# The second attention computes 22 rows instead of 24, its third query tile 384 queries wide

## The chip, the cores and the metric

The kernel runs on all 8 cores of one Trainium2 chip. Each core works alone, without any exchange: four cores share one of the two images, and each gives 16 of its 64 rows of output. The metric is the device time in microseconds of the slowest core, as the median of several runs. TensorE (PE) multiplies matrices, VectorE (DVE), ScalarE (ACT) and GpSimd (POOL) work on elements, SyncE (SP) starts most transfers.

## The reference

Four layers on two images of 64 x 64 pixels with 256 channels, all in float32:

- Layer 0: a two-step ("triangle") attention over rows of the image, layer norms and a feed-forward part.
- Layer 1: full attention of all 4096 pixels over 4096 pixels, `gamma * o + x`.
- Layer 2: full attention again, plus a small channel attention: `x + pos_out + chan_out`, with q and k of 16 channels.
- Layer 3: a 3 x 3 convolution gives, for each pixel and each of 9 taps, a vertical and a horizontal offset and a mask. The sample of tap (ky, kx) is taken by bilinear interpolation at row `i + ky + dy` and column `j + kx + dx`, zero outside the image. The 9 samples are multiplied by `dcn_w`, normalised, and passed through relu.

```
py = ii + ky + dy ; y0 = floor(py) ; y1 = y0 + 1      # rows sampled
out = relu(bn(sum_k  sampled[k] @ dcn_w[k]))
```

So a core that gives 16 rows needs layer 2's result for these rows, for one more row on each side (the convolution), and for as far as its offsets reach.

## The kernel before, in words

Stages run one after the other on each core, each in its own block with a barrier behind it: the triangle attention (layer 0), the first attention (`attention1`, all 8 query tiles of 512 pixels), `project2` (layer 2's q, k, v), the second attention over a window of rows (named `window`), then one block with the offset convolution (`sampling`) and the deformable stage (`deformable`, names with `dcn`).

Each core's image is rolled so that its window begins in row 0. The window has `OWN + 2 * HALO` = 16 + 8 = 24 rows. A query tile (`QT` = 512 pixels) holds 8 rows (`TILE_ROWS`), so the window is 3 query tiles. At the image's upper and lower edge the window is shifted inwards (`first_row`).

`attention` (line 863) works on query tiles t and, within each, on MT = 32 blocks k of 128 keys. For each step k:

- PE: the scores of step k+2, `K[:, block] x Q` with 512 queries as columns (L1024), into one of two PSUM banks. Then, for each of SUB = 4 sub-tiles of 128 queries, three products (L1070, L1072, L1074: hi x hi, lo x hi, hi x lo) that add up in PSUM bank j.
- ACT: two exponentials of the scores, `e` in float32 (L1137) and `e_hi` rounded (L1138).
- DVE: `e_lo = e - e_hi` (L1245), which releases the products.

Into the steps of tile t the "units" of tile t+1 are put: 32 maximum units (a 512-column score matmul L1007 and a maximum over it on DVE, L1157; two in each of steps 7 to 22), 4 channel units (L1020, L1179), and two transposes of the maxima (L1014, L1170). The list `unit_at` fixes their steps. At the end of a tile `finish` on DVE (L1197, L1203, L1207) and `odd_products` on ACT (L1099) divide by the sums and add the residual.

SP loads the next tile, and stores the finished one: to `x3`, the rows in order (L1497), and to `corners`, a table in which each pixel's row holds the four pixels that one bilinear sample needs (L1503, four shifted copies, in 12 or 15 transfers). Of the last window tile only the `x3` store is in the attention's block. Its corner stores are issued in the following block (`finish_window`), while GpSimd gathers the rows of `x3` for the convolution with indirect DMAs (L1655). The deformable stage gathers from `corners` (L1844, 9 taps for each of 8 output tiles), blends on ACT and DVE (L1899, L1885), transposes (L1929) and multiplies (L1942).

`clear_rest` (issued at L1972, as the background of the first attention) writes zeros into the rows of `corners` behind the window.

The offset stage counts samples that fall outside the window (`far`). If there is one, `nc.If` runs the general branch after everything: the attention for the remaining query tiles (`rest`) and the deformable stage once more. The profiled execution shows none of its instructions.

Of the kernel before, what the change touches and what calls it, by code (L numbers as in the profile page):

```python
# [27 lines left out]
P = 128  # L28
# [16 lines left out]
HALO = 4  # L45
WINDOW = OWN + 2 * HALO
WINDOW_TILES = WINDOW // TILE_ROWS
assert WINDOW % TILE_ROWS == 0
# [814 lines left out]
def attention(nc, chip, name, tiles, k_dram, q_dram, v_dram, x_dram, scale, gamma, channel, values, store,  # L863
              background=None, preload=None, y=None, y_free=None, affine=None):
# [17 lines left out]
    NU = len(units)  # L882
    Q_AT = 5
# [15 lines left out]
    with ExitStack() as ctx:  # L899
# [52 lines left out]
        def unit_bank(n, t):  # L952

            return FIRST_BANKS[n % len(FIRST_BANKS)] if t == 0 else 6 + n % 2

        with nc.Block() as block:
            @block.sync
            def _(sp):
                def load(t):
                    u, at = t % 2, slice(tiles[t] * QT, (tiles[t] + 1) * QT)  # L960
                    sp.dma_start(q_raw[:, u, :], q_dram[:, at]).then_inc(loaded[u], 16)
                    sp.dma_start(x_in[:, u], x_dram[at, :].rearrange("(j p) c -> p j c", p=P)).then_inc(loaded[u], 16)
                    if channel:
                        sp.dma_start(cvT[:, u, :], values[:, at]).then_inc(loaded[u], 16)
# [25 lines left out]
                sp.wait_ge(y_done, COUNT * SUB)  # L990
# [9 lines left out]
            def _(pe):  # L1000
                def unit(n, t):
                    u, bank = t % 2, unit_bank(n, t)

                    wait(pe, unit_free, n + 1 - len(FIRST_BANKS) if t == 0 else t * NU + n - 1)
# [39 lines left out]
                for t in range(COUNT):  # L1044
                    for k in range(MT):
# [15 lines left out]
                        for j in range(SUB):  # L1061
# [19 lines left out]
            def _(act):  # L1081
                def q_parts(t):
                    u = t % 2
                    act.wait_ge(loaded[u], 16 * LOADS * (t // 2 + 1))
                    for at in (0, D):
                        nc.scalar.activation(Q[at:at + D, u, :], q_raw[:, u, :], ACT.Copy).then_inc(q_hi, 1)
# [38 lines left out]
                for t in range(COUNT):  # L1125
                    for k in range(MT):
# [10 lines left out]
                        nc.scalar.activation(e[:, k % RING, :], psum[:, 4 + k % 2, :], ACT.Exp, scale=scale)  # L1137
                        nc.scalar.activation(e_hi[:, k % RING, :], psum[:, 4 + k % 2, :], ACT.Exp,  # L1138
# [4 lines left out]
            def _(dve):  # L1143
                def q_low(t):
                    u = t % 2
                    dve.wait_ge(q_hi, 2 * t + 2)
                    nc.vector.tensor_tensor(Q[2 * D:3 * D, u, :], q_raw[:, u, :], Q[0:D, u, :].bitcast(F32),
                                            ALU.subtract).then_inc(q_ready, 1)

                def unit(n, t):  # L1150
                    u, bank = t % 2, unit_bank(n, t)
                    dve.wait_ge(unit_done, t * NU + n + 1)
                    if units[n] == "max":
# [4 lines left out]
                        if n == MAXU - 1:  # L1158
                            dve.wait_ge(unit_free, t * NU + MAXU)
# [8 lines left out]
                    elif units[n] == "turn":  # L1168
# [3 lines left out]
                        if h == 1:  # L1172
                            dve.wait_ge(unit_free, (t + 1) * NU)
# [8 lines left out]
                def finish(t):  # L1182
# [5 lines left out]
                    if channel:  # L1188
                        dve.wait_ge(unit_free, (t + 1) * NU)
                    for j in range(0, SUB, 2):  # L1190
# [6 lines left out]
                        nc.vector.reciprocal(inv[:, j:j + 2, None], psum[:, j:j + 2, C:C + 1]).then_inc(inverted, 1)  # L1197
                        dve.wait_ge(inverted, 2 * t + j // 2 + 1)
                        if gamma is not None:
                            nc.vector.tensor_scalar(inv_g[:, j:j + 2], inv[:, j:j + 2], gam[:], None, ALU.mult)  # L1200
# [4 lines left out]
                    for j in range(1, SUB, 2):  # L1205
# [34 lines left out]
                for t in range(COUNT):  # L1240
                    for k in range(MT):
# [3 lines left out]
                        nc.vector.tensor_tensor(e_lo[:, k % RING, :], e[:, k % RING, :],  # L1245
                                                e_hi[:, k % RING, :].bitcast(F32), ALU.subtract).then_inc(split, 1)
                        if k == 0 and t > 0:
                            finish(t - 1)
                        if t < LAST:
                            if k == Q_AT:  # L1250
                                q_low(t + 1)
                            for w in unit_at[k - 1] if k else ():
                                unit(w, t + 1)
# [3 lines left out]
            def _(pool):  # L1257
# [15 lines left out]
                def channel_parts(t):  # L1273
                    u = t % 2
                    pool.wait_ge(loaded[u], 16 * LOADS * (t // 2 + 1))
                    wait(pool, unit_done, (t - 1) * NU)
                    for at in (0, D):
                        nc.gpsimd.tensor_copy(CV[at:at + D, u], cvT[:, u])
                        pool.drain()
                    low(CV[:, u], cvT[:, u], 2 * D).then_inc(cv_ready, 1)  # L1280
# [199 lines left out]
def corner_store(corners, x3, last=None):  # L1480
# [4 lines left out]
    def pieces(t):  # L1485
        found = []
        for h in range(2):
            for dy in range(2):
                first = t * TILE_ROWS + h - dy
                for row, j0, j1 in ([(first, 0, SUB)] if first >= 0 else [(N + first, 0, 1), (first + 2, 1, SUB)]):  # L1490
# [15 lines left out]
    store.count = lambda t: (t < WINDOW_TILES) + (0 if t == last else len(pieces(t)))  # L1506
# [442 lines left out]
def conv_sequence(nc, x, wq, wk, wv1, wv2, wo, w1, b1, w2, b2, g_agg, be_agg, g_out, be_out,  # L1949
# [28 lines left out]
    def layer2(name, tiles, store, y, preload=None, y_free=None):  # L1978
        attention(nc, chip, name, tiles, qkc[D:2 * D], qkc[0:D], v, x2, float(CR) ** -0.5, None, channel, qkc[2 * D:3 * D],
                  store, preload=preload, y=y, y_free=y_free)  # L1980

    with ExitStack() as ctx:
# [91 lines left out]
```

## Time and profile before

| | us |
|---|---|
| median of 3 runs | 1848.6 |
| the three runs | 1848.6, 1849.06, 1842.04 |
| profiled execution | 1849.73 |
| its span, slowest core (5) | 1847.9 |
| fastest core's span (3) | 1827.8 |
| PE busy in the span | 1612.3 (87%) |
| DVE, ACT, POOL busy | 1243.4, 941.0, 706.1 |

The busy shares are means over stages with different limits, so the stage in question has to be read by itself. In the profiled execution the `window` attention's first maximum unit starts at 1410.7 us, its first product at 1445.2 us, and its last tile is done at about 1628 us. The offset stage follows until 1664 us, and the deformable stage fills the rest.

### The profile page before, as it was taken

The numbers are of one execution on the slowest core, as the hardware profiler recorded it, in microseconds if no ns is written. First come the engines' busy times: TensorE is split into PE (matmuls) and PEld (weight loads), VectorE is DVE, ScalarE is ACT, GpSimd is POOL, SyncE is SP. The second block draws the span as 40 slices with busy tenths as digits, with TensorE's granted clock in tenths as the row PEclk, the third lists the DMA queues.
The fourth block names the chain that finished last, engine by engine and source line by source line (L and its number), as shares of the span: only waits on it lengthen the run. The fifth ranks groups of instructions, "written<-read, shape, count | busy, mean of one in ns | idle before, by whom it ended". The sixth has DMA issues, their size and how long they took to land. (4 is left out here: it accounts for less than half of the span.)

```text
span 1847.9 us, 43073 instructions; the slowest of 8 cores (1827.8 to 1847.9 us)
## 1 busy us (share of the span) xinstructions
PE 1612.3 (87%) x17598; PEld 1412.7 (76%) x17598; DVE 1243.4 (67%) x1841; ACT 941.0 (51%) x2162; POOL 706.1 (38%) x276
## 2 busy tenths in 40 slices
PE   6995899999999999569999999999986899955674
PEld 5883688888888889448889889889884799934453
DVE  2337888888988888178667767866446767426554
ACT  4664355555555545354555555555555465623332
POOL 1001998988988988061110110110003300015542
PEclk9997899999999999859999999999986899976888
DMA  3336311211111110146000000000066020258773
GB/s 78 67 65 208 78 26 42 51 35 41 50 36 42 44 39 21 32 137 225 25 25 1 25 25 3 24 25 13 8 172 166 23 60 14 58 142 240 241 253 113
DMA packets 105220, 137.34 MB, mean 74 GB/s; under 512 B 19463, under 2 KB 85785, under 8 KB 105017
## 3 DMA queue, kind: packets, MB, share of 16 engines
q1 hardware_dynamic: 92041, 87.20, 17.5%
q0 software_dynamic: 12976, 47.32, 8.0%
q8 instruction: 142, 2.33, 0.6%
q14 instruction: 61, 0.50, 0.1%
HBM read 87.16 MB, written 47.32 MB: 73 GB/s over the span
## 5 line engine op out<-in xcount | busy, mean ns | idle before, releaser
L830 POOL TENSOR_TENSOR W_pool<-V,v 128x2048 f32<-128x2048 f32 x96 | 491.1, 5184 | 87.1 <-PE psum L563 57.8
L806 DVE TENSOR_TENSOR W<-V,psum 128x2048 f32<-128x2048 f32 x160 | 400.2, 2557 | 6.5 <-ACT v L686 6.5
L1070 PE MATMUL psum<-attention_V_hi,attention_e_hi 128*128 128x258 f32 x1024 | 294.8, 288 | 19.6 <-DVE attention_e_lo L1245 15.6
L1074 PE MATMUL psum<-attention_V_hi,attention_e_lo 128*128 128x258 f32 x1024 | 289.8, 283 | 0.0
L1072 PE MATMUL psum<-attention_V_lo,attention_e_hi 128*128 128x256 f32 x1024 | 288.3, 282 | 0.0
L1137 ACT ACTIVATE attention_e<-psum 128x512 f32<-128x512 f32 x256 | 153.4, 599 | 208.4 <-PE psum L1024 208.2
L1245 DVE TENSOR_TENSOR attention_e_lo<-attention_e,attention_e_hi 128x512 fp32r<-128x512 f32 x256 | 179.6, 708 | 111.4 <-ACT attention_e_hi L1138 111.2
L1070 PEld LDWEIGHTS psum<-attention_V_hi,attention_e_hi 128*128 128x128 f32 x1024 | 194.4, 190 | 34.7 <-DVE attention_e_lo L1245 18.6
L1072 PEld LDWEIGHTS psum<-attention_V_lo,attention_e_hi 128*128 128x128 f32 x1024 | 195.1, 191 | 9.5
L1074 PEld LDWEIGHTS psum<-attention_V_hi,attention_e_lo 128*128 128x128 f32 x1024 | 194.3, 190 | 0.0
L1157 DVE TENSOR_REDUCE attention_tops<-psum 128x1 f32<-128x512 f32 x256 | 163.7, 685 | 34.6 <-PE psum L1007 34.5
L563 PE MATMUL psum<-W,att 128*32 128x256 f32 x2560 | 180.0, 401 | 5.5 <-DVE W L806 5.5
L1288 POOL TENSOR_TENSOR attention_x_in<-attention_x_in,attention_gain_row 128x1024 f32<-128x1024 f32 x8 | 19.6, 2447 | 359.7 <-DMA attention_x_in<-x_dram 359.5
L1138 ACT ACTIVATE attention_e_hi<-psum 128x512 fp32r<-128x512 f32 x256 | 152.2, 595 | 0.0
L563 PEld LDWEIGHTS psum<-W,att 128*32 128x32 f32 x2560 | 129.3, 183 | 23.3 <-issue 13.5
L1942 PE MATMUL psum<-dcn_w,dcn_bT 128*128 128x256 f32 x288 | 94.4, 460 | 31.5 <-issue 19.4
L751 ACT ACTIVATE o<-psum,inverse_sums 128x256 f32<-128x256 f32 x256 | 118.1, 536 | 6.8 <-PE psum L563 6.7
L1885 DVE SCALAR_TENSOR_TENSOR dcn_blend<-dcn_pix,weight,dcn_blend 128x256 f32<-128x256 f32 x216 | 96.9, 506 | 33.1 <-issue 19.6
L563 PE MATMUL psum<-W_pool,att 128*32 128x256 f32 x1536 | 109.0, 389 | 3.7 <-POOL W_pool L830 3.7
L672 ACT ACTIVATE OT<-psum 128x64 f32<-128x64 f32 x128 | 28.8, 225 | 161.5 <-PE psum L576 160.2
L1070 PE MATMUL psum<-window_V_hi,window_e_hi 128*128 128x258 f32 x384 | 110.0, 286 | 0.7 <-DVE window_e_lo L1245 0.4
L1074 PE MATMUL psum<-window_V_hi,window_e_lo 128*128 128x258 f32 x384 | 109.0, 284 | 0.0
(244 smaller groups left out, 3330.3 us busy)
## 6 DMA issues: line engine op xcount, KB each, us to landing
corners_dram<-attention_zeros SPq DMA_DIRECT2D x19, 512.0 KB
e_dram<-S SPq DMA_DIRECT2D x16, 512.0 KB, 5.9
att<-e_dram SPq DMA_DIRECT2D x64, 128.0 KB, 2.9
x_in<-in_x_dram SPq DMA_DIRECT2D x32, 128.0 KB, 2.2
x_in<-in_x_dram SPq DMA_DIRECT2D x64, 64.0 KB, 2.8
x_row<-in_x_dram SPq DMA_DIRECT2D x32, 128.0 KB, 2.1
x_dram<-xn SPq DMA_DIRECT2D x32, 128.0 KB, 2.1
h_dram<-h_out SPq DMA_DIRECT2D x32, 128.0 KB
```

What stands on the lines that cost most here:

```text
L563: m_ = nc.tensor.matmul(psum[32 * q:32 * q + QUAD * HEADS, SUMS[c % 2], g * C:(g + 1) * C], heads[:, :, c * LC + l], slot[:, l, :], start= ...
L751: m_ = nc.scalar.activation(o[:, n % 2, g * C:(g + 1) * C], psum[:, SUMS[n % 2], g * C:(g + 1) * C], ACT.Copy, scale=inverse[:, s, c, g:g ...
L806: nc.vector.tensor_tensor(W[:, w % WS], V2[:, c * LC:(c + 1) * LC, :], psum[:, V1[s % 2], None, a * C:(a + 1) * C].broadcast_to([P, LC, C] ...
L830: nc.gpsimd.tensor_tensor(W_pool[:, w % WP], V2[:, c * LC:(c + 1) * LC, :], v1[:, s % 2, a, None, :].broadcast_to([P, LC, C]), ALU.mult).t ...
L1070: nc.tensor.matmul(psum[:, j, 0:C + 2], e_hi[:, k % RING, part], V_hi[:, k, :], start=first, stop=False)
L1072: nc.tensor.matmul(psum[:, j, 0:C], e_hi[:, k % RING, part], V_lo[:, k, :], start=False, stop=False)
L1074: m = nc.tensor.matmul(psum[:, j, 0:C + 2], e_lo[:, k % RING, part], V_hi[:, k, :], start=False, stop=final)
L1137: nc.scalar.activation(e[:, k % RING, :], psum[:, 4 + k % 2, :], ACT.Exp, scale=scale)
L1138: nc.scalar.activation(e_hi[:, k % RING, :], psum[:, 4 + k % 2, :], ACT.Exp, scale=scale).then_inc(raised, 1)
L1157: nc.vector.tensor_reduce(tops[:, j, c:c + 1], psum[:, bank, :], AX.X, ALU.max).then_inc(unit_free, 1)
L1245: nc.vector.tensor_tensor(e_lo[:, k % RING, :], e[:, k % RING, :], e_hi[:, k % RING, :].bitcast(F32), ALU.subtract).then_inc(split, 1)
L1885: m = nc.vector.scalar_tensor_tensor(out=slot, in0=pix[:, s % 2, t, k * C:(k + 1) * C], scalar=weight[:, s, t, k:k + 1], in1=slot, op0=ALU ...
```

## The change

The window becomes 22 rows (`HALO` 3 instead of 4). It still is three query tiles, but of the third only 6 rows, 384 queries or 3 sub-tiles, are computed. `attention` gets a parameter `last_sub`: for the last tile, loads, casts, scores, exponentials, splits, products, the finish and the stores are cut to 384 columns or 3 sub-tiles, and its units fall from 38 to 29 (24 maximum, 3 channel, 2 turns). The other attentions are called without it and issue what they did. The general branch now computes query tiles 2 to 7 in whole, since tile 2 is only partly there. `clear_rest` clears two rows more (21 transfers instead of 20). The core's own rows, the convolution and the deformable stage are the same, with other starting rows.

```diff
-HALO = 4
+HALO = 3
 WINDOW = OWN + 2 * HALO
-WINDOW_TILES = WINDOW // TILE_ROWS
+WINDOW_TILES = -(-WINDOW // TILE_ROWS)
+WINDOW_LAST = (WINDOW - (WINDOW_TILES - 1) * TILE_ROWS) * N // P
...
+    subs = [SUB] * LAST + [last_sub or SUB]
...
+    last_units = [n for n in range(NU) if units[n] == "turn" or (n // MC if n < MAXU else n - MAXU) < subs[LAST]]
...
+    def unit_place(n, t):
+        return t * NU + units_of(t).index(n)
...
-            return FIRST_BANKS[n % len(FIRST_BANKS)] if t == 0 else 6 + n % 2
+            return FIRST_BANKS[n % len(FIRST_BANKS)] if t == 0 else 6 + units_of(t).index(n) % 2
...
                 def scores(t, k):
-                    nc.tensor.matmul(psum[:, 4 + k % 2, :], K[:, k * P:(k + 1) * P], Q[:, t % 2, :],
+                    at = slice(0, subs[t] * P)
+                    nc.tensor.matmul(psum[:, 4 + k % 2, at], K[:, k * P:(k + 1) * P], Q[:, t % 2, at],
...
                             for w in unit_at[k]:
-                                unit(w, t + 1)
+                                if w in units_of(t + 1):
+                                    unit(w, t + 1)
...
-                        for j in range(SUB):
+                        for j in range(subs[t]):
...
-                        nc.scalar.activation(e[:, k % RING, :], psum[:, 4 + k % 2, :], ACT.Exp, scale=scale)
-                        nc.scalar.activation(e_hi[:, k % RING, :], psum[:, 4 + k % 2, :], ACT.Exp,
+                        at = slice(0, subs[t] * P)
+                        nc.scalar.activation(e[:, k % RING, at], psum[:, 4 + k % 2, at], ACT.Exp, scale=scale)
+                        nc.scalar.activation(e_hi[:, k % RING, at], psum[:, 4 + k % 2, at], ACT.Exp,
...
-                        nc.vector.tensor_tensor(e_lo[:, k % RING, :], e[:, k % RING, :],
-                                                e_hi[:, k % RING, :].bitcast(F32), ALU.subtract).then_inc(split, 1)
+                        at = slice(0, subs[t] * P)
+                        nc.vector.tensor_tensor(e_lo[:, k % RING, at], e[:, k % RING, at],
+                                                e_hi[:, k % RING, at].bitcast(F32), ALU.subtract).then_inc(split, 1)
...
-                    for j in range(0, SUB, 2):
+                    for j in range(0, subs[t], 2):
+                        pair = slice(j, min(j + 2, subs[t]))
...
-                    for j in range(1, SUB, 2):
+                    for j in range(1, subs[t], 2):
                         dve.wait_ge(odd_read, 2 * t + j // 2 + 1)
...
     def store(sp, t, y_slot, sem):
-        if t < WINDOW_TILES:
-            sp.dma_start(x3[t * QT:(t + 1) * QT, :].rearrange("(j p) c -> p j c", p=P), y_slot).then_inc(sem, 16)
+        if x3 is not None:
+            sub = last_sub if t == last else SUB
+            sp.dma_start(x3[t * QT:t * QT + sub * P, :].rearrange("(j p) c -> p j c", p=P), y_slot[:, 0:sub]).then_inc(sem, 16)
...
-        store = corner_store(corners, x3, last)
+        store = corner_store(corners, x3, last, WINDOW_LAST)
         with nc.cleanup_on_exit():
-            layer2("window", range(WINDOW_TILES), store, y, offset_constants)
+            layer2("window", range(WINDOW_TILES), store, y, offset_constants, last_sub=WINDOW_LAST)
...
-                layer2("rest", range(WINDOW_TILES, NT), corner_store(corners, x3), y, y_free=window_done)
+                layer2("rest", range(WINDOW // TILE_ROWS, NT), corner_store(corners, None), y, y_free=window_done)
```

## Rows read from the trace of the kernel before

**Rows 1.** Spans of two cores: us, mean granted TensorE clock.

```profile
core 1: 1830.3 us, clock 0.944
...
core 5: 1847.9 us, clock 0.934
```

**Rows 2.** Busy by stretch: PE, PEld, DVE, ACT, POOL; granted clock, DMA share, GB/s.

```profile
1508.00:1567.00 59.00, 57.44 (x417) 53.60 (x416) 44.59 (x78) 33.61 (x63) 2.47 (x3) 1.00 0.20 57
1567.00:1627.00 60.00, 59.20 (x461) 57.05 (x459) 26.03 (x45) 37.41 (x71) 0.00 (x0) 1.00 0.16 45
...
1632.00:1660.00 28.00, 14.84 (x88) 6.17 (x91) 3.68 (x15) 3.69 (x6) 8.63 (x9) 0.61 0.74 210
```

**Rows 3.** Who waited for whom, 1445 to 1632 us: total, times, longest.

```profile
ACT window_e L1137 <- PE psum L1024: 67.6, 86, 1.1
...
PE psum L1070 <- DVE window_e_lo L1245: 0.4, 1, 0.4
```

**Rows 4.** Timeline, last tile of the second attention: start us, us, engine, line.

```profile
1590.02 0.40 PE L1024 MATMUL psum<-window_Q,window_K 98*128 98x512 f32 x1
...
1590.25 0.28 PE L1070 MATMUL psum<-window_V_hi,window_e_hi 128*128 128x258 f32 x1
...
1590.45 0.60 ACT L1137 ACTIVATE window_e<-psum 128x512 f32<-128x512 f32 x1 [0.56 <-PE psum L1024]
...
1590.95 0.59 ACT L1138 ACTIVATE window_e_hi<-psum 128x512 fp32r<-128x512 f32 x1
...
1591.57 0.69 DVE L1245 TENSOR_TENSOR window_e_lo<-window_e,window_e_hi 128x512 fp32r<-128x512 f32 x1 [0.96 <-ACT window_e_hi L1138]
1591.67 0.40 PE L1024 MATMUL psum<-window_Q,window_K 98*128 98x512 f32 x1
```

**Rows 5.** Groups by form: ScalarE copies from PSUM at two widths.

```profile
L241 ACT ACTIVATE xT<-psum 128x512 f32<-128x512 f32 x32 | 19.1, 597 | 54.1 <-PE psum L202 54.1
...
L1446 ACT ACTIVATE p_xT<-psum 128x256 f32<-128x256 f32 x32 | 12.3, 384 | 17.9 <-PE psum L1415 17.9
```

**Rows 6.** Timeline, middle tile, a step with two maximum units.

```profile
1531.24 0.40 PE L1024 MATMUL psum<-window_Q,window_K 98*128 98x512 f32 x1
...
1531.48 0.63 PE L1007 MATMUL psum<-window_K,window_Q 96*128 96x512 f32 x2
...
1533.36 0.40 PE L1024 MATMUL psum<-window_Q,window_K 98*128 98x512 f32 x1
```

**Rows 7.** Timeline, end of the last tile.

```profile
1625.97 0.17 DVE L1197 RECIPROCAL window_inv<-psum 128x2 f32<-128x2 f32 x1 [2.00 <-PE psum L1074]
...
1627.40 0.75 DVE L1207 TENSOR_TENSOR layer_y<-layer_y,window_x_in 128x256 f32<-128x256 f32 x2
1628.17 0.38 SPq L1497 DMA_DIRECT2D x_dram<-layer_y  x1
```

**Rows 8.** What SP waited for, 1600 to 1700 us: total, times, longest.

```profile
SPq L956 <- DMA x_dram<-layer_y: 3.1, 1, 3.1
```

**Rows 9.** Timeline of SP: corner stores of the last tile.

```profile
1632.79 12.53 SPq L1503 DMA_DIRECT2D corners_dram<-layer_y  x12
```

**Rows 10.** The chain that ended last: start us, us, what.

```profile
1639.70 6.92 DMA off_x_in<-x_dram,off_index
...
1648.47 7.21 PE psum L1686 x36
...
1663.87 0.94 POOL dcn_pix L1844
```

**Rows 11.** Timeline of SP: clearing of corners in the first attention.

```profile
833.00 22.73 SPq L1972 DMA_DIRECT2D corners_dram<-attention_zeros  x20
892.59 0.32 SPq L961 DMA_DIRECT2D attention_q_raw<-fg_dram  x1
```

**Rows 12.** Core 1, gathers of the deformable stage: first and last start.

```profile
L1844 POOL DMA_INDIRECT dcn_pix<-corners_dram,place x72: 933/989/1155, 1668.2 to 1798.7; - x72
```

**Rows 13.** Timeline, second half of the offset convolution.

```profile
1657.39 4.49 PE L1686 MATMUL psum<-off_xT,off_w 128*32 128x512 f32 x36
```

More of the change, by code:

```diff
@@ L882, in attention, with units_of @@
     NU = len(units)
+    last_units = [n for n in range(NU) if units[n] == "turn" or (n // MC if n < MAXU else n - MAXU) < subs[LAST]]
+    def units_of(t):
+        return last_units if t == LAST else range(NU)
+    def unit_place(n, t):
+        return t * NU + units_of(t).index(n)
     Q_AT = 5
@@ L959, in load @@
                 def load(t):
-                    u, at = t % 2, slice(tiles[t] * QT, (tiles[t] + 1) * QT)
-                    sp.dma_start(q_raw[:, u, :], q_dram[:, at]).then_inc(loaded[u], 16)
-                    sp.dma_start(x_in[:, u], x_dram[at, :].rearrange("(j p) c -> p j c", p=P)).then_inc(loaded[u], 16)
+                    u, sub = t % 2, subs[t]
+                    at = slice(tiles[t] * QT, tiles[t] * QT + sub * P)
+                    sp.dma_start(q_raw[:, u, 0:sub * P], q_dram[:, at]).then_inc(loaded[u], 16)
+                    sp.dma_start(x_in[:, u, 0:sub], x_dram[at, :].rearrange("(j p) c -> p j c", p=P)).then_inc(loaded[u], 16)
                     if channel:
-                        sp.dma_start(cvT[:, u, :], values[:, at]).then_inc(loaded[u], 16)
+                        sp.dma_start(cvT[:, u, 0:sub * P], values[:, at]).then_inc(loaded[u], 16)
                 def load_k(c):
@@ L1002, in unit @@
                     u, bank = t % 2, unit_bank(n, t)
-                    wait(pe, unit_free, n + 1 - len(FIRST_BANKS) if t == 0 else t * NU + n - 1)
+                    wait(pe, unit_free, n + 1 - len(FIRST_BANKS) if t == 0 else unit_place(n, t) - 1)
                     if units[n] == "max":
@@ L1084, in q_parts @@
                     act.wait_ge(loaded[u], 16 * LOADS * (t // 2 + 1))
+                    cols = slice(0, subs[t] * P)
                     for at in (0, D):
-                        nc.scalar.activation(Q[at:at + D, u, :], q_raw[:, u, :], ACT.Copy).then_inc(q_hi, 1)
+                        nc.scalar.activation(Q[at:at + D, u, cols], q_raw[:, u, cols], ACT.Copy).then_inc(q_hi, 1)
                 def v_part(p):
@@ L1196, in finish @@
                         wait(dve, odd_read, (t - 1) * 2 + j // 2 + 1)
-                        nc.vector.reciprocal(inv[:, j:j + 2, None], psum[:, j:j + 2, C:C + 1]).then_inc(inverted, 1)
+                        nc.vector.reciprocal(inv[:, pair, None], psum[:, pair, C:C + 1]).then_inc(inverted, 1)
                         dve.wait_ge(inverted, 2 * t + j // 2 + 1)
                         if gamma is not None:
-                            nc.vector.tensor_scalar(inv_g[:, j:j + 2], inv[:, j:j + 2], gam[:], None, ALU.mult)
+                            nc.vector.tensor_scalar(inv_g[:, pair], inv[:, pair], gam[:], None, ALU.mult)
                             dve.drain()
@@ L1204, in finish @@
                                                        in1=x_in[:, u, j, :], op0=ALU.mult, op1=ALU.add).then_inc(y_done, 1)
-                    for j in range(1, SUB, 2):
+                    for j in range(1, subs[t], 2):
                         dve.wait_ge(odd_read, 2 * t + j // 2 + 1)
@@ L1252, in _ @@
                             for w in unit_at[k - 1] if k else ():
-                                unit(w, t + 1)
+                                if w in units_of(t + 1):
+                                    unit(w, t + 1)
                 finish(LAST)
@@ L1477, in _, with corner_store @@
                     nc.vector.tensor_tensor(cqk[:, s, :], psum[:, 4 + s % 2, C:CV], b_m[:, C:CV], ALU.add).then_inc(v_copied, 1)
-def corner_store(corners, x3, last=None):
+def corner_store(corners, x3, last=None, last_sub=SUB):
     def pieces(t):
-        found = []
+        found, sub = [], last_sub if t == last else SUB
         for h in range(2):
@@ L1489, in pieces @@
                 first = t * TILE_ROWS + h - dy
-                for row, j0, j1 in ([(first, 0, SUB)] if first >= 0 else [(N + first, 0, 1), (first + 2, 1, SUB)]):
+                for row, j0, j1 in ([(first, 0, sub)] if first >= 0 else [(N + first, 0, 1), (first + 2, 1, sub)]):
                     for dx, x0, x1, col in ((0, 0, N, 0), (1, 1, N, 0), (1, 0, 1, N - 1)):
@@ L1504, in store_corners @@
                          y_slot[h * N + x0:h * N + x1, j0:j1, :]).then_inc(sem, 16)
-    store.count = lambda t: (t < WINDOW_TILES) + (0 if t == last else len(pieces(t)))
+    store.count = lambda t: (x3 is not None) + (0 if t == last else len(pieces(t)))
     store.corners = store_corners
@@ L1976, in conv_sequence, with layer2 @@
     store_x2.count = lambda t: 1
-    def layer2(name, tiles, store, y, preload=None, y_free=None):
+    def layer2(name, tiles, store, y, preload=None, y_free=None, last_sub=None):
         attention(nc, chip, name, tiles, qkc[D:2 * D], qkc[0:D], v, x2, float(CR) ** -0.5, None, channel, qkc[2 * D:3 * D],
-                  store, preload=preload, y=y, y_free=y_free)
+                  store, preload=preload, y=y, y_free=y_free, last_sub=last_sub)
     with ExitStack() as ctx:
```

24 lines of the change are left out of this document (13 added, 11 removed).

## The prediction

> **What bounds the kernel now.** I read the table of cores first. Core 5 is the slowest, with a span of 1847.9 us, while core 1 needs 1830.3 us [rows 1]. The profiled execution took 1849.7 us, 1.8 us of it outside the span. That is 1.1 us over the median of the three timed runs, 1848.6 us, whose lowest is 1842.0 us.
>
> Then the table by stretch, around the second attention ("window" in the names). Its middle query tile ends near 1567 us and its last one near 1627 us. In both stretches PE is busy all but 1 to 2 us, at a granted clock of 1.00 (the level of 2.4 GHz), while ACT is busy only 33.6 and 37.4 us and DVE 44.6 and 26.0 us [rows 2]. The waits say the same: ACT waits 67.6 us for scores, PE waits 0.4 us for the split probabilities [rows 3]. So a column taken off PE in this attention is time taken off the path, as long as nobody else becomes late. Behind it the path goes over the store of the last tile, the gather of x3, the offset convolution and then the deformable stage, one after the other.
>
> **The last tile, on PE.** One step k of it is one score matmul (512 columns) and twelve products (256 or 258 columns). The score starts at 1590.02, the first product at 1590.25 and the next score at 1591.67 [rows 4]: 0.235 us for the score (rounded rows allow 0.23 to 0.24), 1.42/12 = 0.118 us for a product, 1.65 us for a step. The change leaves nine products and a score of 384 columns. The products save 32 x 3 x 0.118 = 11.3 us. No row shows 384 columns. The nearest are 256 (0.118) and 512 (0.235), so 0.118 to 0.235, and in between 0.176: I take 32 x 0.059 = 1.9 us, bounds 0 and 3.7. Together 13.2 us, a new step of 1.24 us.
>
> The Trainium skill ("TensorE: Matmul & The Clock Gate", Back-to-back issue gap) has N/2.4 + 2.5 ns for an isolated gap and says that real streams of loads and matmuls differ. By it, an estimate, a product would be 110 ns and three of them with a quarter of a score 0.38 us, so 12.3 us for this part instead of 13.2. The rows have 118 ns, so the sum stays with the rows.
>
> **Do ACT, DVE or a latency take over?** In one step ACT's two exponentials start 0.50 us apart and the second lasts 0.59, 1.09 us in all [rows 4]. Even if 384 columns cost as much as 512 that is below 1.24. They should cost less: a 512-wide copy is 597 ns and a 256-wide one 384 ns [rows 5], so about 490 for 384 and near 0.9 us for the pair. DVE's split is 0.69 us at most. PE asks for the split of a step two steps after its score. Score, both exponentials and split take about 0.43 + 1.09 + 0.03 + 0.69 = 2.24 us at the old width, against 2 x 1.24 + 0.18 = 2.66 us. So 0.4 us of cover is left even at the old durations, about 0.9 us with the new ones. Cost: nothing. If the cover failed for a whole tile, the 0.15 us between 1.24 and 1.09 says how close ACT is; nothing in the rows makes it cross.
>
> **The units of the last tile, run during the middle tile.** With two maximum units a step is 1533.36 - 1531.24 = 2.12 us, against 1.65 without them: 0.235 us each, on PE's own time [rows 4, 6]. Eight fewer save 1.9 us. One channel unit of 256 columns goes too, like a product 0.12 us. Sum 2.0 us; below, if DVE set that pace, the eight reductions would be worth at least nothing, so 0 to 2.2 us. The added order of units and banks changes only which of banks 6 and 7 is used. The reciprocal of the odd pair shrinks from two columns to one and I count nothing for it.
>
> **The tail of the last tile.** DVE starts the first reciprocal at 1625.97, when the first two sub-tiles are complete, and the two final additions take 0.75 us from 1627.40 to the store at 1628.17 [rows 7]. The last step's three removed products ran after that first reciprocal, so their 0.35 us, counted above, are not on this path. Instead one of the two additions goes, 0.33 to 0.4 us. The two cancel.
>
> **The stores and the gather.** SP waits 3.1 us for the 512 KB store to x3 [rows 8]. It becomes 384 KB. The bounds are 0 (all latency) and a quarter, 0.8 us; I take 0.4. Then SP issues twelve corner stores in 12.5 us while GpSimd gathers x3, and the gather on the path, issued at 1639.70, takes 6.9 us to land in a stretch with 210 GB/s moving [rows 2, 9, 10]. The corner bytes of the last tile, four shifted copies of 512 KB, fall by a quarter, from 2 MB to 1.5 MB. At most the latency falls to the 3.1 us that SP waited for the undisturbed 512 KB store, which takes 3.8 us away; nothing goes at all, if SP's issues shorten too and keep the queues as full. I take 1.0 us, nearer to nothing because the rate of the corner traffic may stay.
>
> The first attention's clearing of corners gets a 21st store (19.5 blocks of 512 KB become 20.5). Those are issued from 833.0 on, over 22.7 us, long before SP's next duty at about 892 us [rows 11]. Cover of more than 30 us hides one more, about 1.1 us. Without that cover it would cost 1.1.
>
> The deformable stage starts when planning is done and its own instructions don't change. I move it as a block, cost 0, bounds below.
>
> **Sum.** 13.2 + 2.0 + 0.4 + 1.0 = 16.6 us. From the profiled 1849.7 this is 1833.1, from the median 1848.6 it is 1832.0. The lowest of the three runs lies further from the median than the highest, so I forecast 1831.5 us.
>
> **Rivals.**
> 1. *The deformable stage gives part of it back.* From its first gather to the end core 5 needs 1847.9 - 1663.9 = 184.0 us, core 1 only 1830.3 - 1668.2 = 162.1 [rows 1, 10, 12]. The work is the same, so 22 us of difference come from how gathers, clock and cores meet, and the slowest core is the one that counts. For it: gathers load the DMA queues, and a shift of 16 us changes when cores collide. Against: all eight cores shift by the same amount. Price: a third of that spread, 7 us, gives 1839.
> 2. *More than the sum.* The first half of the offset convolution takes 7.2 us and the second 4.5, the same 36 matmuls, with the clock granted at 0.61 over that stretch [rows 2, 10, 13]. If the clock rises earlier, or the corner traffic lets the gather land up to 3.8 us sooner, 4 to 5 us come on top: 1827. The Trainium skill ("TensorE: Matmul & The Clock Gate", What's actually happening) says that the number of matmuls run at the lower clock differs between runs of one kernel; by that this gain may come or go, in a run of either kernel.
> 3. *Slower: the general branch is taken.* The window shrinks from four halo rows to three, so an offset that reaches more than two rows beyond a core's own rows sends that core into the branch that computes query tiles 2 to 7 and the deformable stage again. Its price from rows: a tile is at least 32 steps of 1.65 us, 52.8 us [rows 4], six of them 317, and the stage 184, so beyond 500 us: about 2340 or more. It decides as soon as one sample of one core leaves. Worked out from the reference's arithmetic on its inputs, the vertical offsets have a standard deviation of 0.50 rows and reach -2.26 and +2.21 anywhere; at the cores' edges the nearest sample stays 0.18 of a row inside the new window. With two halo rows 39 samples would be outside; with three, none. This speaks against it, nearly for certain.
> 4. *The change doesn't save what it says*, for example because the step stays at 1.65 us as PE is held by something the waits don't show. Then only units, store and gather are left, 3.4 us: 1845. PE's rows are back to back, which speaks against it.
>
> **How the numbers follow.** Forecast 0.80 (its own range 1826 to 1837), rival 1 0.11, rival 2 0.06, rival 3 0.01, rival 4 0.02. The likeliest case gives 1831.5. The bounds of the unknown terms put the gain between 12 and 21 us, and single runs of before spread over 7 us. The range 1824 to 1840 holds the forecast, most of rival 2 and about two thirds of rival 1. A measurement of this kernel tells about 0.5% (9.2 us) from no change, so faster means below 1839.4: 0.94. That is the forecast, rival 2 and most of rival 1. Same takes the rest of rival 1 and rival 4: 0.05. Slower: 0.01.
>
> **What would show it.** In the last tile a step of 1.24 us (score to score) and still almost no idle PE: if it is 1.3 or more, the width of the score or ACT was mis-sized. Middle tile shorter by 2 us, with steps of 1.65 us from where the units ended. The x3 store's wait between 2.3 and 3.1 us, the gather on the path between 4 and 7. First gather of the deformable stage 16 to 17 us earlier on every core; from there to the end, per core, the same within the spread of before. The forecast is wrong if the gain at that first gather is right but the end isn't, which is rival 1.

## The result, and the profile after

The changed kernel is faster, by about 1.2%. In the comparison that goes with the prediction the ratio of its time to that of the kernel before is 0.9885, 95% interval 0.9843 to 0.9927. Two of its four executions took 1824.2 and 1824.6 us; the two others fell in a second, slower state of the chip and are left out of the ratio. Two more comparisons on other occasions gave 0.9921 (0.9867 to 0.9974) and 0.9852 (0.9747 to 0.9957). So the three ratios put the gain at 15 to 27 us, for a forecast of 17 (1848.6 to 1831.5). The 1824.2 us lie only just inside the stated range of 1824 to 1840, and outside the 1826 to 1837 that the prediction gave its main case.

The profiled execution's slowest core is now core 3, not core 5 [rows 1]. From the table of cores of the changed kernel (span, mean granted clock):

```profile
core 3: 1822.3 us, clock 0.938
...
core 5: 1803.5 us, clock 0.942
```

The same marks can be read on all eight cores of both kernels: SP's store of each finished tile to `x3`, its first corner store of the last tile, the first gather of the deformable stage, the end. As means over the eight cores, with the times between marks:

| from, to | before, us | after, us | difference | forecast |
|---|---|---|---|---|
| first key load of the second attention to the first tile's store | 109.1 | 108.8 | -0.3 | 0 |
| to the middle tile's store | 65.0 | 60.7 | -4.3 | -2.0 |
| to the last tile's store | 53.6 | 40.8 | -12.8 | -13.2 |
| to the first corner store (x3 store landing, barrier) | 4.7 | 3.6 | -1.1 | -0.4 |
| to the first gather of the deformable stage | 30.3 | 28.4 | -1.9 | -1.0 |
| to the end | 171.1 | 167.2 | -3.9 | 0 |

The second attention's start did not move (1403.7 us both times). Up to the first gather the gain is 20.4 us, where the forecast had 16.6. The last line is another matter, below. The column "before" rests on one profile of that kernel.

**The last tile.** Timeline of core 3 of the changed kernel, to be held against [rows 4]:

```profile
1594.58 0.34 PE L1037 MATMUL psum<-window_Q,window_K 98*128 98x384 f32 x1
...
1594.60 0.56 DVE L1264 TENSOR_TENSOR window_e_lo<-window_e,window_e_hi 128x384 fp32r<-128x384 f32 x1 [0.68 <-ACT window_e_hi L1154]
...
1594.95 0.49 ACT L1153 ACTIVATE window_e<-psum 128x384 f32<-128x384 f32 x1 [0.38 <-PE psum L1037]
...
1595.34 0.49 ACT L1154 ACTIVATE window_e_hi<-psum 128x384 fp32r<-128x384 f32 x1
...
1595.83 0.34 PE L1037 MATMUL psum<-window_Q,window_K 98*128 98x384 f32 x1
```

Score to score is 1.25 us, forecast 1.24, and 1.65 before. All ACT operations are shorter (0.49 us a piece) and ACT still waits for each score, by the group's row:

```profile
L1153 ACT ACTIVATE window_e<-psum 128x384 f32<-128x384 f32 x32 | 15.7, 491 | 12.7 <-PE psum L1037 12.7
```

The table by stretch of the same core (columns as in [rows 2]) shows both tiles still bound by PE at the full clock, and the offset stage at a low one:

```profile
1515.00:1575.00 60.00, 58.85 (x438) 55.64 (x437) 39.70 (x70) 34.74 (x67) 1.98 (x3) 1.00 0.19 52
1577.00:1616.00 39.00, 37.45 (x301) 37.24 (x299) 17.12 (x34) 24.92 (x57) 0.00 (x0) 1.00 0.24 62
1621.00:1649.00 28.00, 16.87 (x106) 7.33 (x106) 7.22 (x34) 4.52 (x8) 9.12 (x10) 0.71 0.84 200
```

**Store and gather.** SP's wait for the x3 store is 2.1 us instead of 3.1 [rows 8], and the twelve corner stores need 10.1 us instead of 12.5 [rows 9]. The first fence is SP's wait, the second its timeline:

```profile
SPq L967 <- DMA x_dram<-layer_y: 2.1, 1, 2.1
```

```profile
1616.26 0.38 SPq L1519 DMA_DIRECT2D x_dram<-layer_y  x1
1619.85 10.07 SPq L1525 DMA_DIRECT2D corners_dram<-layer_y  x12
```

In the chain of waits the gather on the path took 3.4 us instead of 6.9, and the two halves of the convolution 6.3 and 4.4 us, where core 5 of the kernel before had 7.2 and 4.5 [rows 10, 13]:

```profile
1626.75 3.41 DMA off_x_in<-x_dram,off_index
...
1633.34 6.28 PE psum L1708 x36
...
1641.40 4.44 PE psum L1708 x36
```

Core 3 is a favourable one; over all cores the gather's mean fell from 6.5 to 4.1 us. The convolution did not change: its first half took 6.5 us as a mean over the cores before and 6.4 after, its second half 4.5 us on every core of both, and the mean granted clock from the first corner store to the first gather of the deformable stage was 0.68 and 0.69.

### The profile page after: what moved, and what is told of

The parts are those of the page before. It is cut to its first block and busy times, and to the rows that moved or that the text cites. A ratio compares the mean times of both kernels' runs of the same rounds, so it can differ in the third digit from the quotient of the medians.

```text
span 1822.3 us, 42853 instructions; the slowest of 8 cores (1803.5 to 1822.3 us)
## 1 busy us (share of the span) xinstructions
PE 1591.1 (87%) x17493; PEld 1393.5 (76%) x17493; DVE 1236.0 (68%) x1831; ACT 933.1 (51%) x2161; POOL 704.2 (39%) x276
## 5 line engine op out<-in xcount | busy, mean ns | idle before, releaser
L1964 PE MATMUL psum<-dcn_w,dcn_bT 128*128 128x256 f32 x288 | 87.4, 431 | 31.2 <-ACT dcn_bT L1940 18.9
L1037 PE MATMUL psum<-attention_Q,attention_K 98*128 98x512 f32 x256 | 103.5, 405 | 2.9 <-ACT attention_e_hi L1154 2.1
L1019 PE MATMUL psum<-attention_K,attention_Q 96*128 96x512 f32 x256 | 88.4, 438 | 16.6 <-DVE attention_Q L1164 12.5
```

Source lines behind the costliest of these rows:

```text
L1964: m = nc.tensor.matmul(psum[:, 4 + s % 2, 0:C], bT[:, n % 2, k, :], w[:, t, k, :], start=(t == 0 and k == 0), stop=(t == TAPS - 1 and k == ...
```

## The experiments

Two accounts of the surplus in the middle tile were to be told apart. Theory A: it comes from ScalarE's wait for the next tile's load, in step 5. Rival B: it comes from the fewer units. The trace of before had the stall in it, but on core 5, the only one I had followed, it was mildest: ScalarE idle for 2.2 us, put down by the table of waits to PE's scores, and PE's clock still at 1.00. This is core 3 of the kernel before, ScalarE's timeline, and the same core by stretch (columns as in [rows 2]):

```profile
1513.53 0.59 ACT L1138 ACTIVATE window_e_hi<-psum 128x512 fp32r<-128x512 f32 x1
1517.09 1.29 ACT L1086 ACTIVATE window_Q<-window_q_raw 32x512 fp32r<-32x512 f32 x2 [2.96 <-DMA window_cvT<-qkc_dram]
```

```profile
1517.00:1519.00 2.00, 0.77 (x7) 0.57 (x5) 0.00 (x0) 1.86 (x4) 1.67 (x3) 1.00 0.58 183
1519.00:1521.00 2.00, 1.10 (x6) 0.79 (x7) 1.45 (x2) 2.00 (x5) 0.80 (x1) 1.00 0.57 125
1521.00:1523.00 2.00, 2.00 (x14) 1.90 (x13) 1.35 (x3) 0.67 (x2) 0.00 (x0) 0.67 0.74 196
1523.00:1525.00 2.00, 2.00 (x11) 2.00 (x11) 0.69 (x1) 0.87 (x2) 0.00 (x0) 0.50 0.56 153
```

After the exponentials of 1513.53, ScalarE goes on to the casts of the next tile's q, and waits 3.0 us for the last of three loads (q, x, channel values), which SP could only issue once the tile before was finished. PE finishes the products it has and then waits until ScalarE has read the next scores and DVE has split them: it is busy 0.77 and 1.10 of two times 2 us. Then its granted clock falls to 0.50, the level of 1.2 GHz, for about 3 us (the 0.67 is a stretch in which the fall comes part of the way through). After the change, on the same core:

```profile
1516.74 0.59 ACT L1154 ACTIVATE window_e_hi<-psum 128x512 fp32r<-128x512 f32 x1
1519.42 1.07 ACT L1101 ACTIVATE window_Q<-window_q_raw 32x384 fp32r<-32x384 f32 x2 [2.08 <-DMA window_cvT<-qkc_dram]
```

```profile
1520.00:1522.00 2.00, 1.32 (x10) 0.96 (x8) 0.37 (x1) 1.98 (x5) 1.49 (x2) 1.00 0.53 158
1522.00:1524.00 2.00, 1.78 (x14) 1.62 (x14) 1.94 (x4) 1.56 (x4) 0.00 (x0) 1.00 0.53 115
1524.00:1526.00 2.00, 2.00 (x16) 1.92 (x16) 0.80 (x2) 1.09 (x2) 0.00 (x0) 1.00 0.68 187
1526.00:1528.00 2.00, 2.00 (x16) 1.86 (x16) 1.92 (x4) 1.08 (x2) 0.00 (x0) 1.00 0.58 146
```

The load is a quarter smaller, the wait 2.1 us, PE idle for 0.9 us, and the clock stays at 1.00. Seven of the eight cores of before had middle tiles of 65.0 to 65.7 us, and core 5 had 62.9. Seven of after have 59.9 to 60.7, and core 0 has 62.7. In both kernels the tiles near the higher figure (65.0 to 65.7, and 62.7) are those in which the clock fell, and the others those in which it stayed at 1.00. Core 5 of before, with a wait of 2.2 us and no fall, can be set beside the cores of after with waits of 2.2 to 2.4 us and no fall, 60.5 to 60.7 us: there the two kernels differ by 2.2 to 2.4 us, not by 4.3.

**The changed kernel again.** `after_again` and `after_third`, no edit.

> The changed kernel itself once more, for a tighter ratio and a second profile. My account: 1825 us with the kernel before at 1845, ratio 0.987 to 0.991. By stage, as means over the cores against the kernel before: last tile 12.8 us shorter, middle tile 4 us, store 1.1, from the corner stores to the first gather of the deformable stage 1.9; the deformable stage itself the same within 4 us. Rival (part of the gain is the luck of the deformable stage in those executions): ratio 0.991 or more, with stage marks the same up to the first gather.

> The changed kernel a third time, on whatever chip comes. Stage marks up to the first gather of the deformable stage should repeat (middle tile 60.9, last tile 40.8, 28.0 us from corner stores to first gather), 20 us in all under the kernel before; the ratio should fall between 0.987 and 0.992, with its scatter from the deformable stage, whose length on single cores has gone from 160 to 190 us. Rival: a ratio above 0.993 or stage marks that differ from one profile to the next, so that the sum isn't a property of the kernel.

Measured: ratios 0.9921 and 0.9852. The marks repeat: middle tile 60.9 and 61.2 as means (one and two cores with 62.5 or more, the others between 60.4 and 61.3), last tile 40.8 both times, 27.9 and 28.3 us from corner stores to first gather. The deformable stage took 173.3 and 169.2 us as means, up to 190.5 on one core. So the sum up to that stage is a property of the kernel, and the scatter lies behind it. The ratios themselves missed what was expected, one to each side: 0.9921 is what the rival of `after_again` had said (0.991 or more, with the same marks), and 0.9852 is under the 0.987 of `after_third`. Their intervals hold both. Against the mean of the three profiles of the changed kernel, 60.9, the middle tile gained 4.0 us instead of 4.3.

**Wide loads for the narrow tile.** `full_loads`:

```diff
-                    u, sub = t % 2, subs[t]
+                    u, sub = t % 2, SUB
```

> Changed kernel, but the loads of the last tile (q, x, channel values) are 512 queries wide again; only 384 are used. Theory A: the middle tile's surplus gain (4.3 us measured as a mean, 2.0 forecast) comes from the smaller load, which lands earlier, so ScalarE waits less in step 5 and PE doesn't idle long enough to lose its clock. Then the middle tile goes back from 60.7 to 63 us as a mean over the cores, ScalarE's wait for the load from 2.1 to 3.0 us, and on most cores two steps of about 2.5 us at the lower clock come back. Rival B: the surplus comes from the fewer units (fewer interruptions of PE and DVE). Then the middle tile stays at 60.7.

Measured: the middle tile is 62.0 us as a mean, between the two expectations: five cores lie at 62.4 to 63.0 and three at 60.2 to 60.9. ScalarE's wait for the load, on core 0 (62.8 us) and on core 1 (60.8 us):

```profile
ACT window_Q L1101 <- DMA window_cvT<-qkc_dram: 3.0, 1, 3.0
```

```profile
ACT window_Q L1101 <- DMA window_cvT<-qkc_dram: 2.6, 1, 2.6
```

The direction is A's: with the 512-wide load five cores lose their clock, with the 384-wide one it was one, one and two in three profiles. But which core falls is not settled by the load's size, so a mean of 63 was too much, and 1.0 us of the surplus (62.0 against 60.9) is all that this one profile gives to it. ScalarE's wait, as a mean over the cores, was 3.1 us in the kernel before, 2.2, 2.4 and 2.5 in the changed one and 2.7 here: the load's size explains about half of the shorter wait, and where the rest comes from stays open.

The wait's length does not decide alone either. Core 3 of `full_loads` waited 2.6 us and core 3 of `after_third` 3.0. For each, its wait, then the 3 us from 1524 on (columns as in [rows 2]):

```profile
ACT window_Q L1101 <- DMA window_cvT<-qkc_dram: 2.6, 1, 2.6
1524.00:1527.00 3.00, 3.00 (x15) 2.90 (x14) 1.21 (x3) 1.23 (x3) 0.00 (x0) 0.50 0.67 172
```

```profile
ACT window_Q L1101 <- DMA window_cvT<-qkc_dram: 3.0, 1, 3.0
1524.00:1527.00 3.00, 3.00 (x24) 2.96 (x25) 1.85 (x3) 2.23 (x5) 0.00 (x0) 1.00 0.68 172
```

The shorter wait lost the clock and had a middle tile of 62.4 us, the longer one kept it and had 61.3. At equal waits the fall can be priced: 62.4 us against 60.9 on core 4 of `full_loads` (2.6 us, clock kept), so 1.5 us.

**q on a load of its own, a tile earlier.** `q_first` and `q_first_again` (22 rows), `before_q_first` and `before_q_first2` (24 rows). Besides the lines shown, q's load leaves `load`, whose count `LOADS` falls by one, and `load_q(0)` is issued at the start:

```diff
+                def load_q(t):
+                    u, at = t % 2, slice(tiles[t] * QT, tiles[t] * QT + subs[t] * P)
+                    sp.dma_start(q_raw[:, u, 0:subs[t] * P], q_dram[:, at]).then_inc(q_loaded[u], 16)
...
                 for t in range(COUNT):
+                    if t < LAST:
+                        wait(sp, q_ready, t)
+                        load_q(t + 1)
                     wait(sp, y_done, t * SUB)
...
                 def q_parts(t):
                     u = t % 2
-                    act.wait_ge(loaded[u], 16 * LOADS * (t // 2 + 1))
+                    act.wait_ge(q_loaded[u], 16 * (t // 2 + 1))
```

> Changed kernel, with q of each next tile on a semaphore of its own and loaded a tile earlier, as soon as its buffer is read; ScalarE's casts wait for that alone, in both attentions. Theory A: the stall in step 5 of every tile but the first two disappears. Middle tile of the second attention 59.7 us or less on every core (60.7 now), each of the six boundaries of the first attention 1 to 1.5 us shorter, in all 7 to 10 us: ratio to the kernel before 0.983. Rival: the first attention absorbs it, since ScalarE catches up within three steps and PE has other work there; then only the middle tile shortens, 1 us in all.

> 22 rows with early q again, beside the changed kernel on the same chip. Expected from the stage marks: the first attention with what stands before the second 5 us shorter, the middle tile 1.5, so 0.003 to 0.004 under the changed kernel's ratio (0.983 to 0.988). Rival (the earlier ratio of 0.986 was luck of the deformable stage): the same ratio as the changed kernel within 0.001.

> The kernel before (24 rows) with the same early load of q. Theory A: with the stall gone in both, the middle tiles of this kernel and of the changed one with early q differ by the units alone, 2.0 us (as forecast), where without it they differ by 4.3. So about 61.7 us here, and 7 to 10 us faster than the kernel before plus 2 us from the middle tile. Rival B (surplus from the units): the difference of the middle tiles stays above 4 us.

> 24 rows with early q, for a profile without a disturbed die. Middle tile 61.6 to 62.1 us on all eight cores, 2.2 to 2.7 above the 59.4 us of the kernel with 22 rows and early q; last tile 53.6, start of the second attention near 1398 us. Rival: 64 to 65 on some cores, which would mean that the lower clock in this tile doesn't come from the load.

Core 3 of `q_first`, SP's timeline and ScalarE's:

```profile
1444.33 1.42 SPq L980 DMA_DIRECT2D window_q_raw<-qkc_dram  x1
1505.04 0.38 SPq L974 DMA_DIRECT2D window_x_in<-x_dram  x1
```

```profile
1508.60 1.05 ACT L1109 ACTIVATE window_Q<-window_q_raw 32x384 fp32r<-32x384 f32 x2
1509.68 0.60 ACT L1161 ACTIVATE window_e<-psum 128x512 f32<-128x512 f32 x1
1510.17 0.59 ACT L1162 ACTIVATE window_e_hi<-psum 128x512 fp32r<-128x512 f32 x1
```

q is issued 60 us before x, and the casts start without a wait. The middle tile of `q_first` and `q_first_again` is 59.4 us on all sixteen cores, within 0.03: with the stall, the scatter is gone too. With 24 rows it is 61.9 as a mean in `before_q_first2`, 61.3 to 62.2 on single cores, and 61.5 to 62.1 on the six cores of `before_q_first` whose clock was 1.00 in this tile (the two others had 0.81). So without the stall the two kernels differ by 2.5 us, not by 4.3. Of the 4.3 us, 2.5 belong to the narrower tile's own work, and 1.8 to the stall and the clock (1.5 if the three profiles of the changed kernel are taken). That is theory A, though it had expected 2.0 instead of 2.5; rival B would have kept 4. In the first attention the distance from the first to the sixth store fell from 326.3 to 321.9 us, five boundaries at 0.9 us each, where I had expected 1 to 1.5.

The ratios are 0.9862 (0.9816 to 0.9909) and 0.9821 (0.9689 to 0.9953) for 22 rows with early q, 0.9961 (0.9924 to 0.9997) for 24 rows with it. Beside the changed kernel on the same chip that is 0.006 and 0.003 less. The intervals overlap, and neither the expected 0.983 of `q_first` nor the rival of `q_first_again` can be told from what came, so by whole-kernel time the version is only likely to be better; by stage marks it is 5.6 us ahead at the first x3 store, as means of its two profiles and of the changed kernel's three, and 1.3 to 1.8 us more in the middle tile.

**What the units and the width of a score cost.** `all_units` and `wide_step`, both from `q_first`, both with loads and casts 512 wide again:

```diff
# all_units
-... units[n] == "turn" or (n // MC if n < MAXU else n - MAXU) < subs[LAST]]
+... units[n] == "turn" or n < MAXU or n - MAXU < subs[LAST]]
# wide_step: scores, both exponentials, split
-                        at = slice(0, subs[t] * P)
+                        at = slice(0, QT)
```

> Kernel with 22 rows and early q, but all 32 maximum units of the last tile (with full loads and casts), 8 of them for nothing. Forecast's term: 8 x 0.235 = 1.9 us on the middle tile, 59.4 to 61.3 us on every core, the last tile unchanged. Rival (VectorE's reductions set the pace of these steps, or the units are hidden): 0 to 0.5 us.

> Kernel with 22 rows and early q, but in the last tile the scores, both exponentials and the split are 512 queries wide again (with full loads and casts); the products stay at 3 sub-tiles. If a score costs PE its columns (the forecast's term of 0.059 us per step): step 1.31 us instead of 1.25, last tile 42.6 us instead of 40.8, of the middle tile's last steps two wider scores, 0.12 us. ScalarE's pair of 1.09 us stays below 1.31. Rival: 384 columns cost as much as 512 or ScalarE sets the pace; then the step stays at 1.25.

Measured: `wide_step` has a last tile of 42.6 us, as expected. Its timeline, core 0:

```profile
1584.36 0.39 PE L1045 MATMUL psum<-window_Q,window_K 98*128 98x512 f32 x1
...
1584.78 0.60 ACT L1161 ACTIVATE window_e<-psum 128x512 f32<-128x512 f32 x1 [0.21 <-PE psum L1045]
...
1585.28 0.59 ACT L1162 ACTIVATE window_e_hi<-psum 128x512 fp32r<-128x512 f32 x1
...
1585.66 0.40 PE L1045 MATMUL psum<-window_Q,window_K 98*128 98x512 f32 x1
```

A step is 1.31 us here and 1.25 with 384 columns. So 128 columns of a score are worth 0.056 us by the steps and 0.058 us by the tile (1.74 us on the 30 scores that run in it), forecast 0.059. ScalarE is idle 0.2 us a step even with 1.09 us of exponentials, so it doesn't set the pace. The middle tile came out at 60.1 instead of 59.5: apart from the two wider scores, the wider loads and casts (1.29 us the pair against 1.05) and what depends on them cost some 0.55 us that I had at nothing. No run separates them. `all_units` has a middle tile of 61.75 us; set against `wide_step` without its two wider scores, 59.95, the eight units are worth 1.8 us, forecast 1.9. The last tile is unchanged at 40.8. Each of these two runs has one profile.

**All the corner bytes.** `full_corners`, from `q_first`:

```diff
-        found, sub = [], last_sub if t == last else SUB
+        found, sub = [], SUB
```

> Kernel with 22 rows and early q, but the corner stores of the last tile write 4 sub-tiles again, 2 MB instead of 1.5. Theory: the gather of x3 on the path lands later, its latency as a mean over the cores goes from 4.1 back to about 6.5 us, and from the corner stores to the first gather of the deformable stage it is 30.2 us instead of 28.3; the x3 store's interval stays at 3.6. Rival: the gain there came from the shorter x3 store or the lower traffic of the stage before; then latency stays near 4.1.

Core 0, SP's timeline, then the chain of waits:

```profile
1611.52 12.42 SPq L1533 DMA_DIRECT2D corners_dram<-layer_y  x12
```

```profile
1622.35 5.40 DMA off_x_in<-x_dram,off_index
```

The gather on the path takes 6.1 us as a mean over the cores, 4.0 in `q_first` (on the six cores whose chain shows it) and 6.5 in the kernel before. From corner stores to first gather it is 29.8 us against 28.3. The mean of this stretch is 27.9 to 28.7 us in all nine profiles with 1.5 MB of corner stores, and 29.8 to 30.3 in those with 2 MB. So its gain is that of the corner stores; whether by their bytes or by the time SP takes to issue them, this run does not separate. The x3 store's interval stays at 3.6, so that gain is separate.

**The slow rival's price.** `branch_taken`:

```diff
-    least = -1 if start == 0 else start
+    least = -1 if start == 0 else start + 1
-    greatest = N - 1 if start + WINDOW == N else start + WINDOW - 2
+    greatest = N - 1 if start + WINDOW == N else start + WINDOW - 3
```

> The changed kernel with the limits of the window check drawn in by one row on each inner side, so that the middle cores find samples outside (as many as a window of 20 rows would) and run the general branch; the result is the same. It prices the slow rival: forecast beyond 500 us, from rows 47 us of set-up, six tiles of 53 to 63 us and a deformable stage of 150 to 180, in all 520 to 600 us more on cores 1, 2, 5 and 6; cores 0, 3, 4 and 7 end as before, near 1815. Rival (a cheap branch): under 400 us more.

```profile
core 0: 1802.7 us, clock 0.939
core 1: 2383.3 us, clock 0.933
...
core 5: 2426.9 us, clock 0.929
```

```profile
1806.89 0.34 SPq L979 DMA_DIRECT2D rest_k_raw<-qkc_dram  x1
...
2105.46 126.24 SPq L1525 DMA_DIRECT2D corners_dram<-layer_y  x36
2270.00 106.47 SPq L1856 DMA_DIRECT2D out_dram<-again_y  x8
```

The first fence is the table of cores, the second SP's timeline of core 1: key load of the general attention, corner stores of later tiles, output of the repeated deformable stage. Cores 1, 2, 5 and 6 end at 2383 to 2428 us, the others at 1799 to 1827: about 585 us more on cores 1 and 2 and 607 on cores 5 and 6, the latter a little above the 520 to 600 expected. The whole kernel takes 2430.0 us, where the prediction had 2340 or more. Since a single sample outside the window starts this branch, it would cost a third of the time.

## Why the prediction was right or wrong

- **The last tile** (forecast 13.2 us): measured 12.8 between stores. The step is right to 0.01 us. Two of the 32 narrower scores run in the middle tile, 0.1 us, which the sum had here. The other 0.3 us are at the tile's start, next point.
- **Nobody else late:** right for ScalarE. Its pair takes 0.88 us, near the 0.9 interpolated, and `wide_step` showed that even 1.09 would not have mattered. For DVE it is not quite right: at the start of the last tile it still has the end of the middle tile to do, and PE now waits 0.26 us for a split, on all eight cores, where it did not wait before. The prediction held only the steps in the middle of a tile against each other. Core 3 of the changed kernel:

```profile
1575.32 1.02 DVE L1264 TENSOR_TENSOR window_e_lo<-window_e,window_e_hi 128x384 fp32r<-128x384 f32 x2
...
1575.92 0.39 PE L1084 MATMUL psum<-window_V_hi,window_e_hi 128*128 128x258 f32 x1 [0.26 <-DVE window_e_lo L1264]
```

- **The units and the middle tile** (forecast 2.0 us): this step failed. The eight units were sized well (1.8 against 1.9), but the tile gained 4.3 us. 0.55 us are the narrower load and casts and what hangs on them, costed at nothing, and 1.8 are ScalarE's wait for the tile's load and the fall of PE's clock behind it, which the 24-row kernel without the wait bears out. With 0.1 each for the channel unit and the two scores this makes 4.35. The reading failed at core 5: the forecast followed the slowest core alone, and that core had kept its clock in this tile [rows 2]. PE's waits there named no load, since the waiting engine was ScalarE. The 1.6 us that PE was not busy in this tile [rows 2] were mostly this stall, and were read as nothing.
- **The tail:** cancelled as said. From the start of PE's last product to the x3 store it is 2.06 us before and 2.09 after.
- **The x3 store** (0.4 us, at most 0.8): 1.1 measured, beyond the bound. 512 KB waited 3.1 us and 384 KB 2.1. A quarter of the bytes took a third of the wait; a bound by proportion was too narrow. Why it is more than a quarter stays open.
- **The gather** (1.0 us, at most 3.8): the sign and cause are shown by `full_corners`, the size was 1.9 on the stretch, 2.4 on the gather itself (in the other profiles the gather's mean is 3.9 to 4.5 us with 1.5 MB and 5.6 to 6.1 with 2 MB). I had set it near nothing on the thought that SP's corner traffic would keep its rate; SP's issues did get shorter, and the gather gained nonetheless.
- **The clearing of corners** was hidden: the second attention starts at the same time in both kernels.
- **The deformable stage** moved as a block: the slowest core needed 184.0 us before and 174.5 after, the means are 171.1 and 167.2. I count no gain from that: the mean over the three profiles of the changed kernel is 169.9 us, and `before_q_first2` has 170.6. In eleven profiles of eight cores each (all but `before_q_first` and `branch_taken`), of kernels that leave this stage as it is, it took 157 to 198 us.
- **The forecast of 1831.5** lies above the 1824.2 of the first run by 7 us: 4 are the missed terms. The rest is luck of the execution: the slowest core's second attention began 6.7 us later than that of the slowest core before, and its deformable stage was 9.5 us shorter. So the stage marks test the forecast better than the whole time does. Rival 2 was partly at work, though through the corner stores and not the convolution's clock. Rival 1 did not show in the first comparison. It would explain the 0.9921 of another, in whose profile this stage took up to 190.5 us, but the kernel before was not profiled beside it. Rivals 3 and 4 did not come.
- **The signs named ahead:** the step of 1.24 us and the busy PE held. The middle tile (2 us), the x3 store's wait (2.3 to 3.1 us, measured 2.1) and the first gather of the deformable stage (16 to 17 us earlier, measured 20.4 as a mean) all went further than said, and the gather on the path (4 to 7 us) went below its 4 us on five of the eight cores.

## What to carry to other kernels

Before costing an edit by the slowest core, read the touched stage on every core: here seven of eight lost the clock in a stall that the eighth had only mildly. When a tile gets narrower, its transfers, casts and stores shrink too, and a load that an in-order engine waits for can gate the engine that bounds the kernel. Give the operand that is needed first a semaphore of its own and load it as early as its buffer allows.

## What the runs showed of the hardware that I had not expected

The clock answered to one idle gap in a tile, and not always alike. Six profiles have ScalarE's wait in this place, 48 middle tiles. In the 27 with waits of 1.6 to 2.58 us PE kept its clock of 1.00; in the 7 with 3.05 to 3.9 us it fell to 0.50 for about 3 us; of the 14 with 2.60 to 3.01 us five kept it and nine lost it. The fall cost 1.5 us beyond the gap itself. The Trainium skill ("TensorE: Matmul & The Clock Gate", HAM oscillation — how this bites in real kernels) describes a kernel in which waits of some 3 to 5 us for data let the clock fall, so that the next matmuls start slow. The order of events here agrees, with one fall in a tile of 65 us; the gaps of PE behind which the clock fell were shorter, 1.2 to 2.7 us.

The deformable stage's length differs more between dies and executions than between kernels: in `after_again` cores 0 to 3 needed 177 to 191 us and cores 4 to 7 160 to 165, while in `after_third` it was the other way round, 159 to 166 against 167 to 184. It is not the die alone: in `q_first` core 0 needed 165 us and core 3 of the same die 186. In the same 50 us of `after_again`, core 3 and core 6:

```profile
1700.00:1750.00 50.00, 34.67 (x133) 26.44 (x134) 30.48 (x68) 18.72 (x49) 22.51 (x24) 0.80 0.70 246
```

```profile
1700.00:1750.00 50.00, 32.57 (x159) 24.14 (x157) 38.03 (x84) 21.70 (x56) 31.71 (x33) 1.00 0.83 284
```

Core 3 moves 246 GB/s and has a clock of 0.80, core 6 284 GB/s at 1.00. Whether the gathers come first and the clock falls since PE waits, or the reverse, no run here tells. It stays open, and this stage's scatter is what limits how well a few us can be told from no change in this kernel.
